# Four layer norms on half-width statistics, a re-ordered forward transform, and a spectral loop with two more blocks formed in halves

### Which function is being tuned?

```python
x = x + neighbourhood_attention(_ln_c(x), ...)            # 4 x 56 x 56 tokens of 128 channels
t = x.reshape(4, 3136, 128)
t = t + spectral_filters(_ln_t(t), sigma, phi, M_u, M_phi_plus, M_phi_minus, ...)
x = t.reshape(4, 56, 56, 128)
x = x + rows_and_columns(_ln_c(x), Wself, Wm, Wk)
t = t + recurrence(_ln_t(x), W, V, gamma, beta)           # y = sigmoid(wx_t + y @ V.T), 3136 steps

def _ln(v, eps):                                          # over the 128 channels
    m = mean(v, axis=-1); s = var(v, axis=-1)
    return (v - m) / sqrt(s + eps)

# spectral_filters: U[k] = irfft(Vf[k] * rfft(u)), with and without alternating signs,
# then out = sum_k U_plus[k] @ Mpp[k] + U_minus[k] @ Mpm[k] + a three-tap term, for 16 filters k
```

### What does the change do?

Norm: the variances of the two halves of a chunk go to 16 of the 32 rows of a strip each, so root and reciprocal work on 128 x 224; the spread takes the 32 rows of one strip as its contraction, twice per chunk. Forward: the early banks of the transform alternate between 6, 7 and 0, 1, the turned tokens use two banks instead of four, matrices are turned after the last unit (three pieces by ScalarE, five by VectorE), and the last unit's first quarter is stored by a transfer of its own. Loop: blocks 12 and 13 are formed in halves too; a form waits for ScalarE's copies at group heads only; the product is kept after block 13.

```diff
-HALVES = 12
+HALVES = 14
+EARLY = (6, 0)
+USED_AHEAD = {0: -2, 1: -1, **{group[0]: group[0] - 1 for group in GROUPS[1:]}}
-        spread_w = sb("spread_w", [C, 4, C])
+        spread_w = sb("spread_w", [C, 2, C])
+        half_w = sb("half_w", [C, 2, 32])
...
                 def variances(i):
-                    for u in range(4):
-                        pe.wait_ge(ln_sq, ln * NCH + 4 * i + u + 1)
-                        mm = pe.matmul(bank[4][32 * u:32 * u + 32, 0:CH], mean_w[:, 0:32], S1[:, u, :],
-                                       start=True, stop=True)
+                    for h in range(2):
+                        for u in range(4):
+                            if h == 0:
+                                pe.wait_ge(ln_sq, ln * NCH + 4 * i + u + 1)
+                            mm = pe.matmul(bank[4][32 * u:32 * u + 32, 0:HC], half_w[:, h, :], S1[:, u, h * HC:(h + 1) * HC],
+                                           start=(h == 0), stop=(h == 1), skip_group_check=True)
                 def spread(i):
+                    def half(u, h):
+                        return pe.matmul(bank[5 + u % 3][:, h * HC:(h + 1) * HC], spread_w[32 * u:32 * u + 32, h, :],
+                                         S2[32 * u:32 * u + 32, 1, :], start=True, stop=True, skip_group_check=True)
...
-                    for u in range(4):
-                        if u == 3:
-                            pe.wait_ge(ln_out, ONE + ln * NCH + 4 * i + 1)
-                        pe.matmul(bank[5 + u % 3][:, 0:CH], spread_w[:, u, :], S2[:, 1, :], start=True, stop=True).then_inc(ln_spread, 1)
+                    for h in range(2):
+                        for u in range(3):
+                            mm = half(u, h)
+                            if h:
+                                mm.then_inc(ln_spread, 1)
+                    pe.wait_ge(ln_out, ONE + ln * NCH + 4 * i + 1)
+                    half(3, 0)
+                    half(3, 1).then_inc(ln_spread, 1)
...
-                    act.activation(S2[:, 0, :], bank[4][:, 0:CH], ACT.Sqrt, bias=eps[:, j:j + 1]).then_inc(ln_std, 1)
+                    act.activation(S2[:, 0, :], bank[4][:, 0:HC], ACT.Sqrt, bias=eps[:, j:j + 1]).then_inc(ln_std, 1)
...
             def transform(r, rows, left):
-                    if r and not h:
-                        pe.wait_ge(halved, r)
+                    if r >= 2 and not h:
+                        pe.wait_ge(halved, r - 1)
                     for p in (2 * h, 2 * h + 1):
+                        o = bank[p if h else EARLY[r % 2] + p]
...
-                    pe.wait_ge(g_kept_a, E_BLOCKS * c + USED_BEFORE[k] + 1)
+                    if k in USED_AHEAD:
+                        pe.wait_ge(g_kept_a, E_BLOCKS * c + USED_AHEAD[k] + 1)
                     pe.wait_ge(g_kept_v, E_BLOCKS * c + USED_BEFORE[k] + 1)
...
-                if n in (12, 14):
+                for lo in {15: (0, 16, 32)}.get(n, ()):
...
-                    if k == 1 and not (isinstance(c, int) and c < 2):
+                    if k == 13 and not (isinstance(c, int) and c < 2):
                         keep_product(c - 2, s)
...
-                if n >= 10:
-                    turn_matrices(n - 10)
+                for m in {15: (0, 1, 2, 3, 4)}.get(n, ()):
+                    turn_matrices(m)
...
+                if r == LPH * B:
+                    first.then_inc(u_quarter, 1)
+                    pool.wait_ge(u_quarter, 1)
+                    pool.dma_start(u_d.ap()[LPH - 1, B - 1][:, 0:2 * QUART],
+                                   quarter[0].rearrange("p j r -> p (j r)")).then_inc(u_first, 16)
...
-            for s in range(2):
-                sp.wait_ge(u_stored[s], 8 * LPH * B)
+            sp.wait_ge(u_stored[0], 8 * LPH * B)
+            sp.wait_ge(u_stored[1], 8 * LPH * B - 16)
+            sp.wait_ge(u_first, 16)
             load_chunk(0, 0)
             load_chunk(1, 1)
+            sp.wait_ge(u_stored[1], 8 * LPH * B)
```

More of the change, by code:

```diff
@@ L32 @@
 CPI = T // CH
+HC = CH // 2
 TP = 112
@@ L65 @@
 E_BLOCKS = C // E_BLOCK
-HALVES = 12
+HALVES = 14
 GROUPS = [(0, 1, 2), (3, 4, 5), (6, 7, 8), (9, 10, 11), (12, 13), (14, 15)]
-LANE = [k % 3 if k < HALVES else k % 2 for k in range(E_BLOCKS)]
+LANE = [k % 3 if k < 12 else k % 2 for k in range(E_BLOCKS)]
 USED_BEFORE = [k - 3 if 3 <= k < 14 else k - 2 if k >= 14 else (k - 2, k - 2, k - 5)[k] for k in range(E_BLOCKS)]
+USED_AHEAD = {0: -2, 1: -1, **{group[0]: group[0] - 1 for group in GROUPS[1:]}}
 SPLIT_TOP = 4096.0
@@ L137, in build @@
         S1 = SIDE[:, 0:4 * CH].rearrange("p (s n) -> p s n", s=4)
-        S2 = SIDE[:, 4 * CH:6 * CH].rearrange("p (s n) -> p s n", s=2)
+        S2 = SIDE[:, 4 * CH:5 * CH].rearrange("p (s n) -> p s n", s=2)
+        picks = SIDE[:, 5 * CH:5 * CH + 10]
         small = sb("small", [C, 64])
@@ L250, in build @@
         xt_turned = sem("xt_turned"); xt_kept = sem("xt_kept"); p1_mm = sem("p1_mm"); p0_mm = sem("p0_mm")
-        p1_kept = sem("p1_kept"); halved = sem("halved"); u_made = sem("u_made"); u_stored = [sem("u_stored0"), sem("u_stored1")]
+        p1_kept = sem("p1_kept"); halved = sem("halved"); u_made = sem("u_made"); u_quarter = sem("u_quarter"); u_first = sem("u_first"); u_stored = [sem("u_stored0"), sem("u_stored1")]
         u_loaded = [sem("u_loaded0"), sem("u_loaded1")]; u_used = sem("u_used"); v_cut_out = sem("v_cut_out")
@@ L418, in _ @@
             pool.memset(window, OUTSIDE).then_inc(window_set, 1)
-            pool.memset(spread_w[:, :, :], 0.0).then_inc(pool_set, 1)
+            pool.memset(half_w[:, :, :], 0.0).then_inc(pool_set, 1)
             pool.wait_ge(pool_set, 2)
-            for u in range(4):
[L422 to L425, removed]
+            for h in range(2):
+                pool.memset(half_w[:, h, 16 * h:16 * h + 16], 1.0 / C).then_inc(pool_set, 1)
             for n in range(3):
@@ L458, in unfold @@
                 quarter = [out[:, QUART * i:QUART * (i + 1)] for i in range(4)]
-                pool.tensor_tensor(quarter[0].rearrange("p j r -> p r j"), a, c, ALU.add)
+                first = pool.tensor_tensor(quarter[0].rearrange("p j r -> p r j"), a, c, ALU.add)
+                if r == LPH * B:
[3 more added lines that the diff above has]
+                                   quarter[0].rearrange("p j r -> p (j r)")).then_inc(u_first, 16)
                 pool.tensor_tensor(quarter[1][:, :, 0], b[:, 0], d[:, 1], ALU.add)
@@ L466, in unfold @@
                 pool.wait_ge(u_made, r + 1)
[L468 to L473, removed]
             def cut_filters(c, s):
@@ L482, in cut_filters @@
                                    ).then_inc(v_cut_out, 1)
+            unfold(0, LPH * K, v_f[:, :, :])
+            for n in range(LPH * B):
+                if n >= 2:
+                    pool.wait_ge(u_stored[n % 2], 16 * (n // 2))
+                unfold(n + 1, C, u_f[:, n % 2])
+                at = 2 * QUART if n == LPH * B - 1 else 0
+                pool.dma_start(u_d.ap()[n // B, n % B][:, at:],
+                               u_f[:, n % 2].rearrange("p f r -> p (f r)")[:, at:]).then_inc(u_stored[n % 2], 16)
             def windows(c, s):
@@ L507, in _ @@
                 cut_filters(s, s)
+            pool.wait_ge(u_stored[1], 8 * LPH * B)
+            for s in range(2):
                 windows(s, s)
@@ L598, in _ @@
             pe.wait_ge(gates, 1)
-            pe.wait_ge(spread_set, 4)
+            pe.wait_ge(spread_set, 1)
+            pe.wait_ge(pool_set, 4)
             norm(0)
@@ L719, in turn_tokens @@
                 for h in range(2):
-                    if n >= 2:
-                        pe.wait_ge(xt_kept, 2 * n - 3 + h)
-                    o = bank[4 + 2 * (n % 2) + h]
+                    if n >= 1:
+                        pe.wait_ge(xt_kept, 2 * n - 1 + h)
+                    o = bank[4 + h]
                     for x in range(4):
@@ L731, in transform @@
                         pe.wait_ge(p1_kept, r)
-                    if r and not h:
-                        pe.wait_ge(halved, r)
+                    if r >= 2 and not h:
+                        pe.wait_ge(halved, r - 1)
                     for p in (2 * h, 2 * h + 1):
+                        o = bank[p if h else EARLY[r % 2] + p]
                         for c in range(FC):
-                            mm = pe.matmul(bank[p][0:rows, 0:2 * QUART], left(p, c), table[:, p, c].rearrange("i r f -> i (r f)"),
+                            mm = pe.matmul(o[0:rows, 0:2 * QUART], left(p, c), table[:, p, c].rearrange("i r f -> i (r f)"),
                                            start=(c == 0), stop=(c == FC - 1))
@@ L784, in apply @@
                     mm.then_inc(applied, 1)
-            pe.wait_ge(m_turned_a, 2)
-            pe.wait_ge(m_turned_v, 6)
+            pe.wait_ge(m_turned_a, 3)
+            pe.wait_ge(m_turned_v, 5)
             pe.wait_ge(v_cut_out, 1)
+            pe.wait_ge(halved, LPH * B)
+            pe.wait_ge(p1_kept, LPH * B + 1)
```

(16 more changed lines are left out.)

### Where does the old version spend its time?

How to read it: one execution, slowest core, us unless ns; L and a number is a source line. 1 busy time by engine, 2 the same in 40 slices (tenths; PEclk the granted TensorE clock), 3 DMA queues, 4 the chain that set the end, 5 groups by cost and what they waited for, 6 DMA issues and landing times.

```text
span 3678.4 us, 165894 instructions
## 1 busy us (share of the span) xinstructions
PE 3282.8 (89%) x68861; PEld 1792.4 (49%) x68861; DVE 1485.9 (40%) x3484; ACT 1570.1 (43%) x5660; POOL 579.8 (16%) x738
## 2 busy tenths in 40 slices
PE   5999999987799999988887888888888888888888
PEld 3455555534588888878333333333333333333333
DVE  5767676685677777759782000000000000000000
ACT  3566575632466666643224333333333333333333
POOL 1011010126644444420010000000000000000000
PEclk8999999998799999989999999999999999999999
DMA  5000000035222222244000000000000000000000
GB/s 99 7 13 9 20 2 20 4 123 164 72 41 41 42 42 42 42 108 143 0 0 3 4 4 4 4 4 4 4 4 4 4 4 4 4 4 4 4 4 5
DMA packets 191634, 101.59 MB, mean 28 GB/s; under 512 B 127792, under 2 KB 179444, under 8 KB 189118
## 3 DMA queue, kind: packets, MB, share of 16 engines
q1 hardware_dynamic: 188584, 85.96, 9.9%
q0 software_dynamic: 2896, 13.64, 1.1%
HBM read 56.67 MB, written 42.14 MB: 27 GB/s over the span
## 4 chain that ended last, share of the span: by engine, by line
PE 48%; ACT 15%; issue 7%; DVE 4%; POOL 1%; DMA 0%; DVEq 0%; SPq 0%; ACTq 0%; POOLq 0%
PE bank L868 24%; ACT WORK L1071 14%; PE bank L780 11%; PE bank L758 4%; PE bank L763 3%; PE bank L571 1%; PE bank L813 1%; PE bank L852 1%; PE bank L860 1%; PE bank L586 1%; DVE N L1138 1%; PE bank L845 0%; PE bank L577 0%; DVE y_half L1356 0%; DVE y_half L1357 0%
## 5 line engine op out<-in xcount | busy, mean ns | idle before, releaser
L877 PE MATMUL bank<-spread_w 128*32 128x512 f16 x11656 | 1157.5, 377 | 0.0
L868 PEld LDWEIGHTS bank<-WORK,WT 128*32 128x32 f32 x25088 | 494.7, 108 | 1117.3 <-ACT WORK L1071 1116.8
L1071 ACT ACTIVATE WORK<-bank 128x4 f32<-128x4 f32 x3136 | 545.0, 174 | 1150.9 <-PE bank L868 1150.9
L868 PE MATMUL bank<-WORK,WT 128*32 128x4 f32 x25088 | 769.9, 183 | 181.3 <-ACT WORK L1071 8.3
L1447 DVE COPY WORK<-bank 112x128 f32<-112x128 f32 x112 | 32.7, 292 | 1619.4 <-PE bank L860 1619.4
L1342 DVE COPY G<-bank 128x512 f32<-128x512 f32 x784 | 496.2, 685 | 164.1 <-PE bank L758 98.8
L1022 ACT COPY G<-bank 128x512 f32<-128x512 f32 x784 | 418.7, 594 | 231.2 <-PE bank L758 148.8
L780 PE MATMUL bank<-G,E 128*32 128x128 f32 x12544 | 408.0, 277 | 4.2 <-issue 4.2
L877 PEld LDWEIGHTS bank<-spread_w 128*32 128x32 f16 x11656 | 347.6, 99 | 0.0
L780 PEld LDWEIGHTS bank<-G,E 128*32 128x32 f32 x12544 | 329.1, 110 | 25.4 <-issue 5.4
L529 POOL TENSOR_TENSOR WORK<-X,WORK 128x112 f32<-128x112 f32 x112 | 53.4, 477 | 1753.5 <-ACT WORK L1071 1753.5
(11 more groups left out here) (209 smaller groups left out, 3458.0 us busy)
## 6 DMA issues: line engine op xcount, KB each, us to landing
u_freq_d<-u_f POOLq DMA_DIRECT2D x16, 784.0 KB, 4.3
u_in<-u_freq_d SPq DMA_DIRECT2D x49, 256.0 KB, 3.0
y_freq_d<-y_out SPq DMA_DIRECT2D x196, 64.0 KB, 1.6
y_in<-y_freq_d SPq DMA_DIRECT2D x16, 784.0 KB
out_dram<-WORK SPq DMA_DIRECT2D x448, 14.0 KB
A<-in_x_dram SPq DMA_DIRECT2D x4, 1568.0 KB, 21.6
x_parked_d<-X SPq DMA_DIRECT2D x4, 1568.0 KB, 5.8
X<-x_parked_d SPq DMA_DIRECT2D x4, 1568.0 KB, 10.7
```

The source lines that it names most:

```text
L868: mm = pe.matmul(bank[s][o:o + C // 4, B * t:B * t + B], WT[:, WV_R, o:o + C // 4], prev, start=False, stop=True, skip_group_check=True)
L877: pe.matmul(bank[6][o:o + C // 4, :], filler[:, o:o + C // 4], filler[:, 0:512], start=True, stop=True, skip_group_check=True)
L1071: act.activation(ys[:, s, B * t:B * t + B], bank[s][:, B * t:B * t + B], ACT.Sigmoid).then_inc(y_ready, 1)
```

### What were the times without the change?

| quantity | us |
|---|---|
| median of three runs | 3682.4 |
| the profiled execution's own time | 3680.45 |
| its span in the profile | 3678.4 |
| TensorE busy | 3282.8 (89%) |
| VectorE busy | 1485.9 (40%) |
| ScalarE busy | 1570.1 (43%) |
| GpSimd busy | 579.8 (16%) |
| one round of a norm, start of reciprocal to start of the next (774.29 to 782.56) | 8.27 |
| one chunk of the loop, first full block to first full block (1201.71 to 1214.85) | 13.14 |

### Faster or slower?

The edit saved 1.1% of the run time.

The kernel after takes 3638.5 us, the median of four runs (3635.15 to 3645.18), against 3680.7 before on the same chip. The ratio is 0.9886, with a 95% interval of 0.9873 to 0.9900: 42 us less, half of what was forecast, and just above the range. The profiled execution took 3635.15 us with a span of 3633.0, so the two traces differ by 45.4 us.

The account below looks back on a forecast made before the run. Norms bound by their ring, forward part by GpSimd's pace, loop by a full TensorE, recurrence unchanged. Gains of 47 + 15 + 22 = 84 us give about 3600 us, range 3575 to 3638.

Parts of the forecast that it names:

- The norms, forecast 47 us: Norm rounds: from 8.27 us to about 6.6, 1.7 less in each of 28 rounds, 47 us.
- the ring: Norm round's chain: reciprocal, spread, variances, root, 8.27 us; means, hidden before, now stand in it, making about 6.6.
- the first six spreads: Norm round: the spread's 32-row products run side by side for three strips, about 0.8 us.
- the wait for the first scaled chunk: Norm round: wait after the three strips' spread products, 0.6 us in the sum.
- the last strip's two: Norm round: the fourth strip's spread products, after the wait for the first scaled chunk, 0.8 us.
- The forward part, forecast 15 us: Forward transforms: GpSimd's last unit ends about 11 us earlier, its filter cut opens the loop; early quarter perhaps 4 more.
- Its first half: Forward transforms: TensorE idles 18.8 us at one unit, as VectorE's matrix turning waits for filter transfers; turning moves to the end.
- The early first quarter: End of the forward part: the early first quarter gives perhaps 4 us more.
- these waits: Loop: the coarser wait on ScalarE at block 14 may cost 0.1 us a chunk; fewer waits give about that back.
- The loop, forecast 22 us: Spectral loop, TensorE full: 0.45 us less in each of 48 chunks, 22 us.
- The two half-formed blocks: Loop: blocks 12 and 13 form in 0.6 us as 32 half products, not 1.07 as 16 full ones.
- the feared stall of the coarser waits: Loop: group-head ScalarE waits stall TensorE 1 us or more per chunk; with no spread overlap, near 3710; slower given 0.02.

### Why was the prediction wrong?

**The main cause.** The prediction let only three stages change and took the rest as fixed. The forecast was a gain of 84 us, and 42 were measured. The attention lost 21.5 us (611.6 to 633.1) without a change to its source: this term the prediction put at nothing. The norm of the new kernel has more TensorE instructions; it stands ahead of the attention's loop and pushes the loop to another place in code memory. TensorE then stops a second time in images two to four of the loop's four, for 3.2 to 3.8 us, shortly behind the jump back, with no wait that another engine ends, and the clock falls afterwards. With the loop's head alone moved back, the kernel took 3624.1 us for 3638.5 and the attention 619.8. With the head alone moved in the kernel before, it took 3689.8 us for 3679.5, and the second stop appeared there. The values read by the products that only keep TensorE busy could have been the cause too, as the change gave them other weights to read; with the old values the kernel took 3640.2 us, so they made no difference. So placement is shown to cost 10 to 14 us.

In each second stop a queue that the profile names "instruction" moves one packet of 16 KB: it starts 1.0 to 1.4 us after TensorE has stopped, and TensorE goes on 1.3 to 1.4 us after it has landed. In the kernel before, and with the head moved back, the same packet comes and TensorE works on. The second stop is therefore read as a wait for code. The trace agrees with the Trainium skill, "Runtime: NRT & Kernel Launch", section "Instruction fetch mechanics", that a taken jump out of the held code makes the engine wait for a load (1.7 to 2.3 us at each jump back, with a packet of 16 KB on that queue each time). The same section calls the crossing from one block of code to the next mostly hidden; the 3.2 to 3.8 us right after a jump were not hidden here.

**What stays open.** Some 7 to 8 us of the attention's loss remain with the head moved back, mostly as short stretches at half the clock: six, and the attention's first 3.2 us, where the kernel before has three. One inside the scores of the first image turned up in the kernel before too once only its code was moved, ahead of any jump back. What sets them off was not isolated.

**The norms, forecast 47 us.** The mechanism was right: three strips spread side by side, the reciprocal off the ring, and the means on it. The four norms gave 38.6 us (10.4 with the start ahead of the first, 9.3, 10.2 and 8.7). The terms were sized too low: the first six spreads took 1.03 us and not 0.8, the wait for the first scaled chunk 0.82 and not 0.6, the last strip's two 1.02 and not 0.8. A round came to 6.90 us and not 6.6, 0.3 in each of 28 rounds, which is the missing 8. This size is that of one trace: with the norms changed alone the four stages gave 35.4 us, and over all traces of the new norms 35 to 41.

**The forward part, forecast 15 us.** This step failed. Its first half held: counted from the stage's first product, TensorE's transforms were over after 135.4 us and not 148.2. But the loop opened after 157.3 and not 159.3, as GpSimd's end, which opens it, had moved by only 2.0. The step had the turning of matrices fit beside GpSimd's last two units, as if the engines did not disturb each other. VectorE's five copies (11.2 us) ran beside four of GpSimd's operations and stretched each from 0.59 to 2.24 us or more, 6.7 us on the very chain that opens the loop. The trace of the kernel before already had one such meeting: VectorE's copy ran into GpSimd's work, took 2.66 us for 1.9, and GpSimd's issue of a store beside it took 1.56 us for 0.57.

```profile
952.34 2.66 DVE L1307 COPY M_st<-m_rows 118x2048 f16<-118x2048 f16 x1
953.56 1.56 POOL L473 DMA_DIRECT2D u_freq_d<-u_f  x1 [0.30 <-POOL u_f L465]
```

With the copies held back until GpSimd had unfolded, its operations kept 0.59 us and the filter cut came 7.8 us sooner in the stage, but the loop then waited for VectorE, for the same total (3637.5 us, one run). The Trainium skill, "SBUF — State Buffer", section "Who interferes with whom", says that a VectorE copy in one of its two-port modes and a GpSimd operation exclude each other for a whole instruction; the 2.24 us beside copies of 2.23 us each agree. Which mode these copies ran in, no run here shows. The early first quarter was to give 4 us more; from the first form to the first applied block the entry shrank by 0.8, from 15.3 to 14.5. Before, it held a wait of 2.7 us for GpSimd's second filter cut, and that wait is gone. But forming the first 16 blocks now takes 12.7 us for 11.2 before (10.6 with the norms changed alone, and 12.7 again with only the forward part undone), though two of them are halves: at the low clock, 1.46 us per 48 products, the loop's new waits for ScalarE at the head of each group cost 0.8 us every time. The prediction held these waits to be free; here they ate most of that gain. Against the kernel before, the stage gained 2.8 us; against the same kernel with the part undone, 7.

**The loop, forecast 22 us.** The mechanism was right and the size a little low: 26.3 us by the table. With this part of the change taken out as well, the loop went from 626.8 to 650.8 us, so 24 are its own. The two half-formed blocks gave 0.37 us a chunk, the groups of three, 2.25 us after and 2.29 before, the rest; the feared stall of the coarser waits shows nowhere in the steady loop, only at its entry.

**The sum.** Forecast: 84. Shown by the traces: 38.6 + 2.8 + 26.3 = 67.7, less 21.5 in the attention, less 0.8 from the inverse transforms, last projections and recurrence together, which gives 45.4 between the traces and 42 between the medians. The 4.5 us gained in the inverse transforms are no effect of the change that can be relied on: the same code took 118.4 to 124.1 us in the five other traces with the new norms, and 120.6 and 123.4 in the two without.

### What carries over to other kernels?

A change to one stage can move the code of every later stage of that engine: where a loop is entered again by a jump, look in the trace for waits marked "issue" at its head and just behind it, and fix the head's place before the change is judged. Work that is free by an engine's idle time is not free beside an engine on the critical chain; look whether that engine's operations have other durations where the two overlap. When half of a ring is taken out, the work that was hidden behind it becomes the ring, so time the hidden part before the gain is counted.

### What did the runs show of the hardware that was not expected?

- Moving one loop's head in code memory changed a 3.68 ms kernel by 10 us (3679.5 to 3689.8), with stops of up to 2.9 us behind the jump; the kernel after had stops of 3.2 to 3.8.
- GpSimd's 128 x 196 operation takes 0.59 us without and 2.24 beside VectorE's 118 x 2048 copies of 16-bit data; ScalarE's copies of the same matrices left it at 0.59.
- A loop's second packet of code can stop TensorE or not, by the loop's place: it started 6.1 to 6.6 us after the first whether the head stood at its place in the kernel before, in the kernel after, at slot 171 or at slot 236, and TensorE either worked on or stood still for up to 3.8 us.
- The half-clock stretches in the attention wander with the placement of code: none inside the scores of the kernel before, one in each of three images after, and two in each of two images with the head moved back.
- The recurrence took 1698.7 us after and 1695.2 before, though nothing in its source changed; it was 1698.0 to 1699.5 in all kernels with the new norms, and 1696.3 in the kernel before with its attention moved. Its place in code was not tested.
